# Block products placed by tables, sums in one pool of PSUM banks, and x loaded between the adjacency tiles

## The edit

The order of blocks comes from one list of steps (a block's transfer and split) and one of products, both made from tables. A table names each block's kind: WHOLE (float32, unsplit), ONE (for one pass), BOTH (for this pass and, right behind, the next), FIRST and SECOND (the two products apart). `NEXT_ORDER` has the kinds in another order, `TAIL_ORDER` puts two, `LAST_TAIL_ORDER` nine, the end of `FIRST_ORDER` three blocks of the next pass beside the last row's, and `LAST_ORDER` has seven WHOLE blocks in the last pass, for which the float32 input of two chunks is kept. Pass 0 pairs rows 0 and 1. All eight PSUM banks form one pool; a sum that spans two passes stays in its bank until it is whole, so `part`, its copies and the additions go. ScalarE makes every copy to `t_agg`. Weight products, the copies and the work after them have places of their own, in eighths of a step. The raw ring has 6 buffers (before: 7), the split ring 9 (before: 7). `x` is loaded by SyncE's queue, a chunk each four steps, and no longer by ScalarE's behind the weights. The degrees have two sums, small norm buffers are doubled, the residual's sum of pass 1 is GpSimd's, and ScalarE does the last norm's scaling.

```diff
-    RAW = 7
-    SPLIT = 7
-    F_BANKS = 4
+    RAW = 6
+    SPLIT = 9
+    BANKS = 8
...
+    ONE, BOTH, FIRST, SECOND, WHOLE = range(5)
     FIRST_ORDER = (
-        [(i, q, False) for i in range(3) for q in range(8)]
-        + [(3, 3, False), (3, 4, False), (3, 0, True), (3, 5, False), (3, 1, True), (3, 6, False), (3, 2, True),
-           (3, 7, False)]
-        + [(4, 4, False), (4, 0, True), (4, 5, False), (4, 1, True), (4, 6, False), (4, 2, True), (4, 7, False),
-           (4, 3, True)]
-        + [(5, 5, False), (5, 0, True), (5, 1, True), (5, 6, False), (5, 2, True), (5, 3, True), (5, 7, False),
-           (5, 4, True)]
-        + [(6, 6, False), (6, 0, True), (6, 1, True), (6, 2, True), (6, 7, False), (6, 3, True), (6, 4, True),
-           (6, 5, True)]
-        + [(7, 7, False)] + [(7, q, True) for q in range(7)]
+        [(0, i, q, WHOLE) for q in range(7) for i in (0, 1)]
+        + [(0, 0, 7, WHOLE)] + [(0, 2, q, WHOLE) for q in range(5)] + [(0, 1, 7, WHOLE)]
+        + [(0, 2, 5, WHOLE), (0, 3, 3, WHOLE), (0, 2, 6, WHOLE), (0, 3, 4, WHOLE), (0, 3, 5, WHOLE), (0, 2, 7, WHOLE)]
+        + [(0, 3, 0, BOTH), (0, 3, 6, WHOLE), (0, 3, 1, BOTH), (0, 4, 4, WHOLE), (0, 4, 0, BOTH), (0, 3, 7, WHOLE),
+           (0, 3, 2, BOTH), (0, 4, 5, WHOLE), (0, 4, 1, BOTH), (0, 4, 6, WHOLE), (0, 4, 2, BOTH), (0, 5, 5, WHOLE),
+           (0, 5, 0, BOTH), (0, 4, 7, WHOLE), (0, 4, 3, BOTH)]
+        + [(0, 5, 1, BOTH), (0, 5, 6, WHOLE), (0, 5, 2, BOTH), (0, 5, 3, BOTH),
+           (0, 5, 7, WHOLE), (0, 5, 4, BOTH)]
+        + [(0, 6, 6, WHOLE), (0, 6, 0, BOTH), (0, 6, 1, BOTH), (0, 6, 2, BOTH), (0, 6, 7, WHOLE), (0, 6, 3, BOTH),
+           (0, 6, 4, BOTH), (0, 6, 5, BOTH)]
+        + [(0, 7, q, BOTH) for q in range(5)]
+        + [(0, 7, q, FIRST) for q in range(5, 7)] + [(0, 7, 7, WHOLE)] + [(0, 7, q, SECOND) for q in range(5, 7)]
+        + [(1, 2, 2, ONE), (1, 3, 3, ONE), (1, 4, 4, ONE)]
     )
     NEXT_ORDER = (
-        [(1, 1, False), (2, 1, False), (2, 2, False), (3, 3, False), (0, 0, False), (1, 0, False), (4, 4, False),
-         (2, 0, False), (5, 5, False), (5, 6, False)]
-        + [(3, q, True) for q in range(3)] + [(5, 7, False)]
-        + [(4, q, True) for q in range(4)] + [(6, 6, False)]
-        + [(5, q, True) for q in range(5)] + [(6, 7, False)]
-        + [(6, q, True) for q in range(6)] + [(7, 7, False)]
-        + [(7, q, True) for q in range(7)]
+        [(0, 1, 1, ONE), (0, 2, 1, ONE), (0, 0, 0, ONE), (0, 5, 5, ONE), (0, 1, 0, ONE), (0, 5, 6, ONE),
+         (0, 2, 0, ONE), (0, 5, 7, ONE), (0, 4, 4, ONE)]
+        + [(0, 3, 0, BOTH), (0, 4, 0, BOTH), (0, 3, 1, BOTH), (0, 4, 1, BOTH), (0, 3, 2, BOTH), (0, 6, 6, ONE),
+           (0, 4, 2, BOTH), (0, 5, 0, BOTH), (0, 5, 1, BOTH), (0, 4, 3, BOTH), (0, 6, 7, ONE), (0, 5, 2, BOTH),
+           (0, 5, 3, BOTH), (0, 6, 0, BOTH), (0, 6, 1, BOTH), (0, 5, 4, BOTH), (0, 6, 2, BOTH), (0, 6, 3, BOTH),
+           (0, 7, 7, ONE), (0, 6, 4, BOTH), (0, 6, 5, BOTH)]
     )
-
-    def order(p):
-        if p == 0:
-            return FIRST_ORDER
-        return [(i, q, e and p < LAST) for i, q, e in NEXT_ORDER]
+    TAIL_ORDER = (
+        [(0, 7, 0, BOTH), (0, 7, 1, BOTH), (1, 2, 2, ONE), (0, 7, 2, BOTH), (1, 3, 3, ONE)]
+        + [(0, 7, q, BOTH) for q in range(3, 7)]
+    )
+    LAST_TAIL_ORDER = (
+        [(1, 7, 7, ONE), (0, 7, 0, BOTH), (1, 3, 3, ONE), (1, 7, 6, ONE), (0, 7, 1, BOTH), (1, 2, 2, ONE),
+         (1, 4, 3, ONE), (0, 7, 2, BOTH), (1, 7, 5, ONE), (1, 3, 2, ONE), (1, 4, 4, ONE), (1, 4, 2, ONE)]
+        + [(0, 7, q, FIRST) for q in range(3, 7)] + [(0, 7, q, SECOND) for q in range(3, 7)]
+    )
+    LAST_ORDER = (
+        [(0, 1, 1, ONE), (0, 2, 1, ONE), (0, 3, 1, WHOLE), (0, 5, 5, ONE), (0, 0, 0, ONE), (0, 5, 6, ONE),
+         (0, 5, 7, ONE), (0, 1, 0, ONE), (0, 4, 1, WHOLE), (0, 5, 2, ONE), (0, 2, 0, ONE), (0, 5, 1, WHOLE),
+         (0, 5, 3, ONE), (0, 3, 0, ONE), (0, 5, 4, ONE), (0, 4, 0, ONE), (0, 6, 6, ONE), (0, 6, 1, WHOLE),
+         (0, 6, 7, ONE), (0, 5, 0, ONE), (0, 6, 3, ONE), (0, 6, 2, WHOLE), (0, 6, 4, ONE), (0, 7, 0, ONE),
+         (0, 6, 5, ONE), (0, 6, 0, ONE), (0, 7, 2, WHOLE), (0, 7, 3, ONE), (0, 7, 1, WHOLE), (0, 7, 4, ONE)]
+    )
+
+    KEPT = [CHUNKS - 1 - q for q in (1, 2)]
+    ORDERS = [FIRST_ORDER] + 3 * [NEXT_ORDER + TAIL_ORDER] + [NEXT_ORDER + LAST_TAIL_ORDER, LAST_ORDER]
...
+            def load_x(k):
+                sp.dma_start(cols(x_rows, k), cols(x_blocks, k)).then_inc(x_loaded[k], 16)
+
+            for g, (p, r, k, h, whole) in enumerate(STEPS):
+                if g % 4 == 0 and g // 4 < CHUNKS:
+                    load_x(g // 4)
...
+            def take(user):
+
+                if BEFORE[user] is not None:
+                    kind, m = BEFORE[user]
+                    if kind == "rows":
+                        pe.wait_ge(rows_out, m + 1)
+                    elif kind == "sum":
+                        pe.wait_ge(agg_out, m + 1)
+                    elif m < CHUNKS:
+                        pe.wait_ge(y_ready, BPC * (m + 1))
                     else:
-                        pe.wait_ge(agg_out, before - CHUNKS + 1)
-                k = chunk(p, q)
-                if whole:
+                        pe.wait_ge(zb_ready, m - CHUNKS + 1)
+                return acc[:, BANK[user], :]
...
+            def whole_step(at, g, k, h):
+                bank, first, ends = begin(at)
+                if SUM_OF[at][0] == 0:
                     pe.wait_ge(x_loaded[k], 16)
-                    wait_raw(pe, g)
-                    for b in range(BPT):
-                        j = k * BPC + h * BPT + b
-                        last = nc.tensor.matmul(bank, x_rows[:, j * P:(j + 1) * P],
-                                                raw[:, g % RAW, b * CW:(b + 1) * CW],
-                                                start=first and b == 0, stop=last_step and b == BPT - 1)
-                    last.then_inc(f_done, 1)
-                    return
+                    rows = cols(x_rows, k)
+                else:
+                    pe.wait_ge(op_ready, op_no(LAST, k) + 1)
+                    rows = kept(k)
+                wait_raw(pe, g)
+                for b in range(BPT):
+                    j = h * BPT + b
+                    last = nc.tensor.matmul(bank, rows[:, j * P:(j + 1) * P], raw[:, g % RAW, b * CW:(b + 1) * CW],
+                                            start=first and b == 0, stop=ends and b == BPT - 1)
+                last.then_inc(f_done, 1)
...
+            for at in range(WEIGHT_AT[-1] + 1):
+                if at in DEGREES_AT:
+                    degrees(DEGREES_AT.index(at))
+                if at in WEIGHT_AT:
+                    times_weight(WEIGHT_AT.index(at))
+                if at in ROWS_AT:
+                    if at == ROWS_AT[0]:
                         pe.wait_ge(ones_ready, 1)
                         pe.wait_ge(w_loaded, 16 * len(WEIGHTS))
-                    if p == 0 and v % CHUNKS == 3:
-                        rows_of_x(v // CHUNKS)
-                    if FINISHED_AT[p * CHUNKS + i] == g + 1:
-                        due = p * CHUNKS + i
-                    if e:
-                        for h in range(2):
-                            early(g + h, p, i, q, h)
-                        if due is not None:
-                            times_weight(due)
-                            due = None
-                    g += 2
-            times_weight(due)
-
-
-        AGG0_AT = 6
-        PART_AT = 6
-        OP_HI_AT = 10
-        AGG_AT = 5
-        BIAS_AT = 7
-        NORM_AT = 8
-        OP_AT = 9
-        TAIL = 12
+                    rows_of_x(ROWS_AT.index(at))
+                if at >= len(PRODUCTS):
+                    continue
+                g, ahead = PRODUCTS[at]
+                p, r, k, h, whole = STEPS[g]
+                if whole:
+                    whole_step(at, g, k, h)
+                else:
+                    split_step(at, g, p + ahead, k, h, e_done if ahead else f_done)
...
+            def sum_out(m):
+
+                key = FINISH[m]
+                act.wait_ge(f_done, F_COUNT[m])
+                if m > 1:
+                    act.wait_ge(z_done, m - 1)
+                nc.scalar.copy(t_agg[:, m % 2, :], acc[:, BANK["sum", m], :]).then_inc(agg_out, 1)
...
-            def part_sum(n):
-
-                p, c = n // CHUNKS, chunk(n // CHUNKS, n % CHUNKS)
-                act.wait_ge(e_done, early_wait(n))
-                if has_part(n):
-                    act.wait_ge(agg_out, n - CHUNKS + 1)
-                nc.scalar.copy(cols(part, c), e_acc[:]).then_inc(part_out, 1)
...
-            act.dma_start(cols(x_rows, 0), cols(x_blocks, 0)).then_inc(x_loaded[0], 16)
-            act.dma_start(cols(x_rows, 1), cols(x_blocks, 1)).then_inc(x_loaded[1], 16)
+            def xt_load(m):
+                if m > 0:
+                    act.wait_ge(rows_done, m)
+                act.dma_start(xt[:], cols(x_t, FINISH[m][1])).then_inc(xt_loaded, 16)
+
```

(152 more changed lines are left out.)

356 lines of the change are left out of this document (157 added, 199 removed), and 12 rows, old and new, of tables (BIAS_AT, NORM_AT, SCALE_AT, SUM_AT).

## The computation

```python
deg = jnp.clip(jnp.sum(adj, axis=1, keepdims=True), 1.0)
x = _layernorm(x + x @ W_self + (adj @ x / deg) @ W_neigh)          # pass 0
x = _layernorm(x + relu(adj @ (x @ L1_kernel) + L1_bias))           # pass 1
h = relu(adj @ (x @ W1) + b1)                                       # pass 2
x = _layernorm(x + relu(adj @ (h @ W2) + b2))                       # pass 3
x1 = silu((adj @ x) @ L3_W + L3_b)                                  # pass 4
x = _layernorm(x + silu((adj @ x1) @ L3_W + L3_b))                  # pass 5
```

## The kernel as it stood

| | |
|---|---|
| median of 3 runs | 1212.03 us (1210.28 to 1212.1) |
| the profiled execution, its time | 1212.07 us |
| the profiled execution, its span | 1210.2 us |
| TensorE matmul busy | 1151.7 us, 95% |
| VectorE busy | 851.2 us, 70% |
| ScalarE busy | 517.1 us, 43% |
| HBM, mean over the span | 230 GB/s |

### One profiled run, no edit

How to read it: one execution, slowest core, us unless ns; L and a number is a source line. 1 busy time by engine, 2 the same in 40 slices (tenths; PEclk the granted TensorE clock), 3 DMA queues, 4 the chain that set the end, 5 groups by cost and what they waited for, 6 DMA issues and landing times.

```text
span 1210.2 us, 13704 instructions
## 1 busy us (share of the span) xinstructions
PE 1151.7 (95%) x4964; PEld 899.1 (74%) x4964; DVE 851.2 (70%) x1177; ACT 517.1 (43%) x579; POOL 60.5 (5%) x40
## 2 busy tenths in 40 slices
PE   4999999999969999999999989999999999998996
PEld 1445666677858888878888877888887888886775
DVE  3878886978798666496555488665677554578996
ACT  0112333335535444464444355444356443455563
POOL 0000000000010000000000010100000000001100
PEclk8999999999989999999999998999999999999998
DMA  8888665555666655677666566566668656667893
GB/s 292 281 288 288 237 235 195 198 214 212 227 221 225 226 206 180 225 271 271 205 206 200 188 241 242 193 208 209 217 224 289 211 205 205 214 239 244 324 336 143
DMA packets 82626, 279.44 MB, mean 231 GB/s; under 512 B 8832, under 2 KB 14208, under 8 KB 82560
## 3 DMA queue, kind: packets, MB, share of 16 engines
q1 hardware_dynamic: 74592, 271.61, 64.3%
q10 hardware_dynamic: 7968, 6.95, 1.8%
HBM read 276.43 MB, written 2.10 MB: 230 GB/s over the span
## 4 chain that ended last, share of the span: by engine, by line
PE 81%; DVE 10%; issue 3%; POOL 2%; DMA 2%; ACT 1%; ACTq 1%; POOLq 0%; DVEq 0%
PE f_acc L285 13%; PE f_acc L286 13%; PE f_acc L290 12%; PE f_acc L274 11%; PE e_acc L309 9%; PE e_acc L307 9%; PE e_acc L308 9%; DVE adj_lo L615 5%; PE z_rows L346 3%; POOL rstd L631 2%; DMA x_rows<-x_blocks 1%; ACT adj_hi L483 1%; DVE stats L514 1%; DVE t_y L555 1%; DVE t_x L583 1%
## 5 line engine op out<-in xcount | busy, mean ns | idle before, releaser
L615 DVE TENSOR_TENSOR adj_lo<-raw,adj_hi 128x1024 fp32r<-128x1024 f32 x440 | 527.5, 1220 | 235.3 <-ACT adj_hi L483 229.3
L483 ACT CAST adj_hi<-raw 128x1024 fp32r<-128x1024 f32 x440 | 447.4, 1049 | 354.1 <-PE e_acc L309 215.7
L285 PE MATMUL f_acc<-adj_hi,op_hi 128*128 128x512 f32 x880 | 352.9, 401 | 0.0
L286 PE MATMUL f_acc<-adj_hi,op_lo 128*128 128x512 f32 x880 | 344.9, 392 | 0.0
L290 PE MATMUL f_acc<-adj_lo,op_hi 128*128 128x512 f32 x880 | 273.4, 392 | 2.8 <-DVE adj_lo L615 2.8
L290 PEld LDWEIGHTS f_acc<-adj_lo,op_hi 128*128 128x128 f32 x880 | 165.1, 189 | 41.9 <-DVE adj_lo L615 7.5
L307 PE MATMUL e_acc<-adj_hi,op_hi 128*128 128x512 f32 x500 | 194.8, 390 | 0.0
L308 PE MATMUL e_acc<-adj_hi,op_lo 128*128 128x512 f32 x500 | 194.5, 389 | 0.0
L309 PE MATMUL e_acc<-adj_lo,op_hi 128*128 128x512 f32 x500 | 194.5, 389 | 0.0
L285 PEld LDWEIGHTS f_acc<-adj_hi,op_hi 128*128 128x128 f32 x880 | 166.6, 189 | 36.3 <-issue 3.3
L286 PEld LDWEIGHTS f_acc<-adj_hi,op_lo 128*128 128x128 f32 x880 | 166.6, 189 | 35.4 <-issue 2.4
(11 more groups left out here) (50 smaller groups left out, 331.9 us busy)
## 6 DMA issues: line engine op xcount, KB each, us to landing
raw<-adj_tiles SPq DMA_DIRECT2D x518, 512.0 KB, 4.5
x_rows<-x_blocks ACTq DMA_DIRECT2D x8, 256.0 KB, 14.0
xt<-x_t ACTq DMA_DIRECT2D x8, 256.0 KB, 4.6
out<-t_x ACTq DMA_DIRECT2D x8, 256.0 KB, 2.5
w<-W ACTq DMA_DIRECT2D x2, 64.0 KB, 12.5
b<-b ACTq DMA_DIRECT2D x2, 64.0 KB, 15.0
w_res<-W_self ACTq DMA_DIRECT2D x1, 64.0 KB, 9.6
w_neigh<-W_neigh ACTq DMA_DIRECT2D x1, 64.0 KB, 10.1
```

What stands on the lines that cost most here:

```text
L285: nc.tensor.matmul(bank, op_block(op_hi, p, j), a_hi, start=first and b == 0, stop=False)
L286: nc.tensor.matmul(bank, op_block(op_lo, p, j), a_hi, start=False, stop=False)
L483: nc.scalar.copy(adj_hi[:, s % SPLIT, :], raw[:, g % RAW, :]).then_inc(hi_ready, 1)
L615: nc.vector.tensor_tensor(adj_lo[:, s % SPLIT, :], raw[:, g % RAW, :], adj_hi[:, s % SPLIT, :].bitcast(fp32), ALU.subtract).then_inc(lo_re ...
```

## Measured

The edit saved 2.8% of the run time.

The change made the kernel faster: 1176.9 us (1176.41 to 1179.17, 4 runs) against 1211.15 us before, ratio 0.9724, interval 0.9704 to 0.9743. That is 34 us.

A forecast was written before the change was run, and what follows sets the result against it. TensorE was taken to set the pace nearly everywhere, losing time in waits and at lower clock. Terms: -11 - 13 - 4 - 3 + 5.6 + 0.4 = -25, so 1187 us, 8 times in 10 between 1170 and 1205.

The forecast's parts named there:

- The start: First 30 us: loading x between tiles and pairing rows ends most of TensorE's 16.4 us wait for x_rows; minus 11 us.
- The turns between passes: Between passes: ScalarE's copies and next-pass blocks close half of PE's 25.3 us of waits for t_agg; minus 13 us.
- The clock: At 260 to 400 us, where the granted clock was 0.96: minus 4 us.
- The last pass: Nine blocks moved ahead and seven unsplit save 3 us of idle; whole tile products add 5.6 us of matmul time.
- The final chain: End of the kernel: the chain, scaled by ScalarE, adds about 0.4 us.
- The strongest way to a slower time: TensorE stands at each pass's block (0, 0), raw ring of 6 stalls on transfers: about 1220 us; slower given 0.08.

## Afterwards

### Why the prediction was right in its direction and most of its size

The change made the kernel 34 us faster, 1211.15 to 1176.9; 25 had been forecast, with 1187 us.

The main cause is that ScalarE, and no longer VectorE, copies each finished sum out of PSUM (to `t_agg`, which TensorE then multiplies with a weight). With VectorE copying again, everything else of the change kept, the kernel took 1212.4 us, 35.5 more. VectorE makes half of every adjacency split and all or part of every norm, in list order. If the copy is listed late it stands behind a norm, and TensorE waits for it: 28.1 us before. If it is listed early, VectorE stands until TensorE ends the sum, and the splits behind it are late: moved up by two steps in the kernel before, the copy made TensorE wait 0.8 us for it but 24.0 us for splits, and the time fell from 1209.4 to 1201.6 us only. Moved up in the changed kernel with VectorE copying, it left 1208.4 us. ScalarE's list has no norms in passes 1 to 4 and room for a 0.59 us copy; after the change TensorE waits 2.3 us for splits and 3.9 us for the copy. All of the 3.9 us lie in the last pass, the only one after pass 0 in which ScalarE scales the norms, and its longest, 2.6 us, is for a copy that stands behind a norm's scaling.

How far this is shown: the 35.5 us is what the engine is worth in the new kernel, whose tables were laid out for ScalarE's copies, with VectorE's copies at the two sets of places that were tried. VectorE's copies at the same places as ScalarE's, one or two steps later, were not run, and neither was the kernel before with nothing changed but ScalarE copying. The 35.5 us is not a share of the 34 us that can be added to others, since the loads of x alone account for 6.4 us more. In the kernel before, the wait itself was 28.1 us, and the dips of the clock behind it came on top. The pool of PSUM banks, the sizes of the two rings, the pairing of rows 0 and 1 and the nine blocks moved ahead of the last pass were not taken back one by one, so what each is worth stays open.

Measured on the two profiled executions (37.2 us apart in span), TensorE stood 31.9 us less and was busy 5.3 us less. Point by point:

- The start, forecast minus 11 us by loading x between tiles (six of its eight chunks had been issued behind ten weight loads). TensorE's idle time there fell from 16.4 to 6.0 us, 10.4. The size was right, the reason was half of it: with x loaded behind the weights again the kernel took 1183.3 us, 6.4 more. The other 3.8 us of idle probably go with pairing rows 0 and 1, which was not run by itself.
- The turns between passes, forecast minus 13 us, "half" of 25.3 us of waits for t_agg. TensorE's idle time in passes 1 to 4 fell by 13.0 us (19.1 to 6.1). The sum came out right, by two parts that the forecast had only put together as "half": all 18.3 us of waits for t_agg that lay in these passes went (the other 7.0 of the 25.3 lay in the last pass), and 4.9 us of waits for op_lo, the last chunk of the next pass's input, came new at the turns into passes 2 and 4. That was the doubt of the prediction, two blocks instead of four ahead of the one that needs this chunk. With the old order of blocks put back at the first four turns these 4.9 us were gone and the kernel took 1173.9 us, 3.0 less and not more; so the order at these turns took no part in the gain, though the forecast had counted on it as well.
- The clock, forecast minus 4 us, from one stretch of 140 us alone. This is the term that was furthest off. The kernel with the seven blocks of the last pass split again has the same products as the kernel before, and TensorE is busy 1142.8 us in it against 1151.7: about 9 us, as far as a difference between two kernels can be put down to the clock. The mean granted clock rose from 0.982 to 0.994. Each dip before follows a gap of TensorE: after the 8.2 us at 346.9 to 355.1 us the matmuls of 512 columns start 0.43 us apart and a little later 0.23 us:

```profile
357.60 0.43 PE f_acc L286
...
361.78 0.23 PE f_acc L286
```

The Trainium skill, page "TensorE: Matmul & The Clock Gate", part 1, describes a gate that passes half the pulses after idleness; these two durations agree. With the gaps closed, the one clear dip left ahead of the last pass lies behind a gap of 2.4 us that ends at 864.8 us (0.95 in 854.6 to 890 us). Not every gap brings a dip: one of 2.4 us that ends at 498.2 us brought none (1.00 in 488 to 515 us).
- Pass 0 behind the start was in no term. TensorE stood 2.6 us there before, in two gaps ahead of the products that sum the degrees, each with a dip of the clock behind it, and 0.0 us after. The degrees' products and sums have new places; none of this was run by itself.
- The last pass, forecast minus 3 us for waits and plus 5.6 for whole products, so a net loss. The idle time of the last pass and the end fell by 5.9 us (20.4 to 14.5), and whole products were not a loss. They took 25.5/28 = 0.91 us a tile, a little over the 0.86 forecast, but with these blocks split the kernel took 1179.6 us, 2.7 more: 2.4 us less TensorE time and 6.6 us more idle behind 1051 us. The step that failed is to price them by TensorE alone, in a pass where no tile is shared by two passes and the DMA share is 0.92 (1100 to 1140 us). By the tile, 0.91 us against 0.66 us split, TensorE's time should even have grown by 7 us; why it grew by 2.4 us only is not shown.
- The final chain, which is part of that idle time, forecast plus 0.4 us, grew by 0.8: from the end of the last matmul to that of the span it is 8.6 us before (from 1201.6) and 9.4 us after (from 1163.6).
- The strongest way to a slower time, TensorE standing at block (0, 0) and a shorter raw ring, came about only as those 4.9 us; TensorE waited for a transfer once, at the start. The 1220 us given for it do not come out of its terms: 1212 + 25 + 5.6 less the 11 of the start is 1232.

These terms add up to the 37.2 us: 10.4 + 13.0 + 2.6 + 5.9 = 31.9 us of idle time, and 8.9 us of busy time less the 3.6 us that the whole products add in the whole kernel (1142.8 to 1146.4).

So the forecast held within its range, and it was short because the clock, the last pass's idle time and pass 0 all gave more than was counted and whole products cost less. The turns' 13 us came true partly by luck, since the 25.3 us that were halved held 7.0 us of the last pass.

### What to carry to other kernels

An instruction that waits for a far-off event belongs on an engine whose next work is not urgent. Before moving it earlier or later in a busy engine's list, look at both prices in the waits: who waits for it, and what stands behind it in the list while it waits. A sum of the wait totals before and after such a move (here, for the copy moved up in the kernel before, 28.1 + 2.8 against 0.8 + 24.0 us) tells whether something was won or only traded. And where a pass has several limits close together, a product that is dearer on the busiest engine can still be cheaper for the kernel: with seven blocks of the last pass multiplied whole TensorE was busy 2.4 us more there and idle 6.6 us less.

### What the runs showed of the hardware

- A copy of 128 x 512 float32 out of PSUM takes 0.59 us on ScalarE and 0.69 on VectorE. The Trainium skill, page "VectorE: DVE Perf Modes", section "The TRN2 errata", gives 172 cycles at 1.2 GHz and one for each element for the one, 120 at 0.96 GHz and one for each element for the other (without its factor for faster modes); the estimates from it, (172 + 512)/1.2 = 570 ns and (120 + 512)/0.96 = 658 ns, are near both.
- 256 KB chunks of x landed in a median of 6.5 us when issued between adjacency tiles on SyncE's queue. Issued on ScalarE's queue, the last six of eight behind ten weight loads, they took 14.0 us in the kernel before and 8.9 us in the changed kernel with only their place put back, so the place by itself is not the whole of the difference.
- The granted clock fell behind gaps of TensorE of 10.8, 8.2, 6.5 and 3.6 us before the change, and behind one of 1.6 us too (0.76 in 188 to 192 us). After the change it did not fall behind a gap of 2.4 us that ends at 498.2 us (1.00 in 488 to 515 us), though it did behind one as long that ends at 864.8 us (0.63 in 864 to 868 us).
